# Values and output projection of an attention block as three fp32r products of split operands

**Profiler page.** The page is one execution under the profiler, slowest core; times in us unless marked ns, Lnnn a source line. Parts: engine busy times, 40 slices in busy tenths (PEclk is TensorE's granted clock), DMA queues, the critical chain, the costliest instruction groups (busy, mean ns, idle before and its releaser), DMA issues.

```text
span 393.9 us, 9614 instructions
## 1 busy us (share of the span) xinstructions
PE 347.4 (88%) x3339; PEld 302.5 (77%) x3339; DVE 296.0 (75%) x552; ACT 196.5 (50%) x474; POOL 107.6 (27%) x176
## 2 busy tenths in 40 slices
PE   4979898889999999999965029999999999999992
PEld 2657666778788877788744019999999999999991
DVE  1964788888888888888885915687878788787880
ACT  1562255555555555555542013565757565665640
POOL 4541523322222222210000240142424243425221
PEclk9999999999999999999996557999999999999998
DMA  6472159910000000000004098566666575754100
GB/s 180 142 250 61 32 182 349 345 50 26 25 24 24 24 24 24 24 24 25 28 25 134 18 315 316 196 216 204 224 198 229 185 260 161 254 166 149 54 0 0
DMA packets 24998, 50.88 MB, mean 129 GB/s; under 512 B 2207, under 2 KB 15240, under 8 KB 24848
## 3 DMA queue, kind: packets, MB, share of 16 engines
q1 hardware_dynamic: 21351, 42.15, 32.6%
q0 software_dynamic: 2816, 7.64, 5.8%
q10 hardware_dynamic: 808, 0.79, 0.6%
HBM read 44.37 MB, written 7.21 MB: 131 GB/s over the span
## 4 chain that ended last, share of the span: by engine, by line
PE 73%; DVE 12%; DMA 4%; ACT 3%; issue 3%; POOL 3%; SPq 1%; DVEq 0%; POOLq 0%; ACTq 0%
PE bank L1022 19%; PE bank L1035 15%; PE bank L881 5%; PE bank L835 5%; PE bank L847 4%; PE bank L960 4%; PE bank L910 4%; DMA work<-token_rows,from_row 3%; PE bank L967 3%; PE bank L922 3%; ACT experts L608 3%; DVE w_ring L1215 2%; PE bank L841 2%; DVE smax L1208 2%; PE bank L755 2%
## 5 line engine op out<-in xcount | busy, mean ns | idle before, releaser
L1022 PE MATMUL bank<-work,w_ring 128*128 128x128 f32 x704 | 84.1, 279 | 0.0
L1022 PEld LDWEIGHTS bank<-work,w_ring 128*128 128x128 f32 x704 | 82.6, 196 | 0.0
L720 ACT ACTIVATE w_up<-experts 128x1024 fp32r x42 | 42.1, 1050 | 49.6 <-PE bank L1035 40.1
L732 ACT ACTIVATE work<-bank,b1T 128x128 f32<-128x128 f32 x176 | 49.8, 365 | 25.3 <-PE bank L1022 25.3
L680 ACT ACTIVATE w_ring<-w_ring 114x456 f32<-114x456 f32 x64 | 36.3, 582 | 33.5 <-DVE w_ring L1215 33.3
L1371 DVE TENSOR_TENSOR w_low<-experts,w_up 128x1024 fp32r<-128x1024 f32 x42 | 49.4, 1218 | 0.7 <-issue 0.6
L1035 PE MATMUL bank<-w_up,act_up 128*128 128x256 f32 x168 | 49.3, 293 | 0.0
L558 POOL DMA_INDIRECT work<-token_rows,from_row x22 | 23.2, 1055 | 95.2 <-DVE work L1384 91.0
L1035 PE MATMUL bank<-w_up,act_low 128*128 128x256 f32 x168 | 47.5, 282 | 0.0
L1035 PE MATMUL bank<-w_low,act_up 128*128 128x256 f32 x168 | 47.4, 282 | 0.0
L1208 DVE TENSOR_REDUCE smax<-bank 114x4 f32<-114x456 f32 x64 | 38.6, 623 | 3.5 <-PE bank L910 3.3
(11 more groups left out here) (163 smaller groups left out, 595.9 us busy)
## 6 DMA issues: line engine op xcount, KB each, us to landing
w_ring<-in_L_ffn_w_dram SPq DMA_DIRECT2D x22, 1024.0 KB, 5.0
experts<-in_L_ffn_w_dram SPq DMA_DIRECT2D x8, 1024.0 KB, 12.4
token_rows<-work SPq DMA_DIRECT2D x16, 228.0 KB
experts<-in_x_dram SPq DMA_DIRECT2D x3, 576.0 KB, 6.9
rows_room<-in_txt_dram SPq DMA_DIRECT2D x1, 1232.0 KB
attn_w<-in_L_ffn_b_dram SPq DMA_DIRECT2D x1, 1024.0 KB, 6.3
experts<-in_L_tok_W_proj_dram ACTq DMA_DIRECT2D x2, 384.0 KB, 5.7
experts<-in_L_attn_w_attn_dram SPq DMA_DIRECT2D x1, 768.0 KB, 4.5
```

The source lines that it names most:

```text
L720: act.activation(w2_up[:, part, :], w2_sb[:, bass.ds(e, 1), part, :], ACT.Copy)\
L732: ins = act.activation(actT[:, par, c, :], bank[2 * par + c // 4][:, c % 4 * 128:(c % 4 + 1) * 128], ACT.Gelu, bias=b1T[:, bass.ds(e * FC ...
L1022: ins = pe.matmul(bank[2 * par + n][:, j * 128:(j + 1) * 128], w1_now[:, slot, c, f * 128:(f + 1) * 128], blkT[:, par, c, :], start=(c == ...
```

**Old kernel.**

| what | value |
|---|---|
| median of three runs | 397.17 us (396.31 to 399.38) |
| profiled execution, its own time | 395.84 us |
| its span | 393.9 us |
| busy share: TensorE, VectorE, ScalarE, GpSimd | 88%, 75%, 50%, 27% |
| 130 to 140 us: TensorE, VectorE, ScalarE, GpSimd busy | 10.00, 8.63, 5.69, 1.93 us |
| values / output projection in the chain of a steady step (2 fp32 matmuls, 4 records) | 0.87 us each |
| spacing of the fp32r matmuls 128x128 by 128x256 of L1035, back to back at 320 us | 0.12 us (23 in 2.7 us) |
| first scores of attention on TensorE; first row maximum on VectorE | 45.81 us; 47.49 us |
| ScalarE's copies of the last two transposed weights (L619) | from 36.81 us, 1.08 us together |
| granted clock of TensorE at 24 to 208 us; at 208 to 212; at 212 to 216 | 1.00; 0.72; 0.50 |

**Task.**

```python
h = tokens(x)                              # 16 images, 36 patches + 1 class token, 256 wide
h = concatenate([h, txt], axis=1)          # 16 x 114 x 256, float32
# attention, 16 heads of 16
qkv = einsum('btc,oc->bto', layernorm(h), w_attn)
q, k, v = split(qkv, 3)
attn = softmax(where(mask, -inf, q @ k.T * DK ** -0.5))
h = h + einsum('btc,oc->bto', (attn @ v), w_proj)
# experts: the one of 8 with the largest logit
logits = layernorm(h).reshape(-1, 256) @ gate_w
e = argmax(logits)
h = h + softmax(logits)[e] * (gelu(x @ w1[e] + b1[e]) @ w2[e] + b2[e])
```

**Patch.** Three operands of attention are split in an upper part, rounded to fp32r, and a lower part, the difference: the transposed normalised rows, the attention output and the two weights. ScalarE writes the upper parts, GpSimd the lower parts; the value projection and the output projection become three products each. The weight parts are computed once, ahead of GpSimd's first layer norm. The output projection is moved behind the router logits in TensorE's order. The buffers of the experts' parts hold the new parts.

```diff
+            def lower_w(n, whole, up, low):
+                pool.wait_ge(wT_upper, n + 1)
+                pool.tensor_tensor(low, whole, up.bitcast(F32), ALU.subtract).then_inc(wT_split, 1)
+
+            def lower_xnT(n, par):
+                pool.wait_ge(xnT_upper, n + 1)
+                if not early(n, 2):
+                    pool.wait_ge(v_ps, n - 1)
+                pool.tensor_tensor(xnT_low[:, par], xnT[:, par], xnT_up[:, par].bitcast(F32), ALU.subtract)\
+                    .then_inc(xnT_split, 1)
+
+            def lower_oT(b):
+                pool.wait_ge(oT_upper, b + 1)
+                if not early(b, 1):
+                    pool.wait_ge(proj_ps, b)
+                pool.tensor_tensor(oT_low, oT, oT_up.bitcast(F32), ALU.subtract).then_inc(oT_split, 1)
+
+            lower_w(0, w_attnT[:, :, 2 * E:3 * E], wv_up, wv_low)
+            lower_w(1, w_projT, wp_up, wp_low)
             ln1_rstd(0)
             ln1_rstd(1)
             tile_rstd(TILES - 2)
             ln1_rstd(2)
             tile_rstd(TILES - 1)
+            lower_xnT(0, 0)
             pool.wait_ge(xn_ready, 2)
...
                 if ahead is not None:
                     pool.wait_ge(xnT_ps, s + 1)
                     normalise(ahead, par)
+                if n is not None:
+                    lower_xnT(n, 1 - par)
+                if b is not None:
+                    lower_oT(b)
...
             for g in range(4):
                 keep_wT(g)
+                if g >= 2:
+                    up = (wv_up, wp_up)[g - 2]
+                    whole = (w_attnT[:, :, 2 * E:3 * E], w_projT)[g - 2]
+                    act.wait_ge(wT_copied, g + 1)
+                    act.activation(up, whole, ACT.Copy).then_inc(wT_upper, 1)
...
-                act.activation(xnT[:, par, :, :], V[:, E:E + EC * T].rearrange("p (k t) -> p k t", k=EC),
-                               ACT.Copy).then_inc(xnT_copied, 1)
+                source = V[:, E:E + EC * T].rearrange("p (k t) -> p k t", k=EC)
+                act.activation(xnT[:, par, :, :], source, ACT.Copy).then_inc(xnT_copied, 1)
+                act.activation(xnT_up[:, par], source, ACT.Copy).then_inc(xnT_upper, 1)
+
+            def upper_oT(b):
+                act.wait_ge(o_done, b + 1)
+                if not early(b, 1):
+                    act.wait_ge(proj_ps, b)
+                act.activation(oT_up, oT, ACT.Copy).then_inc(oT_upper, 1)
...
                     act.activation(x2T[:, :, :], OX[:, 0:EC * T].rearrange("p (k t) -> p k t", k=EC),
                                    ACT.Copy).then_inc(x2T_copied, 1)
+                if b is not None:
+                    upper_oT(b)
                 if f is not None:
                     exponentiate(0)
...
             def project_v(n, par):
-                for k in range(EC):
-                    ins = pe.matmul(V[0:T, 0:E], xnT[:, par, k, :], w_attnT[:, k, 2 * E:3 * E],
-                                    start=(k == 0), stop=(k == EC - 1))
+                pe.wait_ge(xnT_upper, n + 1)
+                pe.wait_ge(xnT_split, n + 1)
+                if early(n, 1):
+                    pe.wait_ge(wT_split, 2)
+                terms = ((xnT_up, wv_up), (xnT_up, wv_low), (xnT_low, wv_up))
+                for i, (x_part, w_part) in enumerate(terms):
+                    for k in range(EC):
+                        ins = pe.matmul(V[0:T, 0:E], x_part[:, par, k, :], w_part[:, k, :],
+                                        start=(i == 0 and k == 0), stop=(i == 2 and k == EC - 1))
                 ins.then_inc(v_ps, 1)
+
+            def project_out(b):
+                pe.wait_ge(oT_upper, b + 1)
+                terms = ((oT_up, wp_up), (oT_up, wp_low), (oT_low, wp_up))
+                for i, (o_part, w_part) in enumerate(terms):
+                    if i == 2:
+                        pe.wait_ge(oT_split, b + 1)
+                    for k in range(EC):
+                        ins = pe.matmul(O[0:T, PROJ:PROJ + E], o_part[:, k, :], w_part[:, k, :],
+                                        start=(i == 0 and k == 0), stop=(i == 2 and k == EC - 1))
+                ins.then_inc(proj_ps, 1)
...
                     project_qk(n, 1 - par)
-                if b is not None:
-                    pe.wait_ge(o_done, b + 1)
-                    for k in range(EC):
-                        ins = pe.matmul(O[0:T, PROJ:PROJ + E], oT[:, k, :], w_projT[:, k, :],
-                                        start=(k == 0), stop=(k == EC - 1))
-                    ins.then_inc(proj_ps, 1)
...
                     ins.then_inc(logit_ps, 1)
+                if b is not None:
+                    project_out(b)
                 if f is not None:
                     probs_T(0)
```

More of the change, by code:

```diff
@@ L151, in fusion_program, with halves @@
         w2_low = sb("w2_low", [128, FC, E], F32R)
+        wv_up, wp_up = w2_up[:, 0:EC, :], w2_up[:, EC:2 * EC, :]
+        wv_low, wp_low = w2_low[:, 0:EC, :], w2_low[:, EC:2 * EC, :]
+        def halves(room):
+            flat = room[:, :, :].rearrange("p c s -> p (c s)")
+            pairs = flat[:, 0:2 * EC * T].rearrange("p (s k t) -> p s k t", s=2, k=EC)
+            return pairs, flat[:, 2 * EC * T:3 * EC * T].rearrange("p (k t) -> p k t", k=EC)
+        xnT_up, oT_up = halves(act_up)
+        xnT_low, oT_low = halves(act_low)
         attn_w = sb("attn_w", [128, EC * 3 * E + EC * E])
@@ L273, in fusion_program @@
         xnT_copied = sem("xnT_copied")
+        xnT_upper = sem("xnT_upper")
+        xnT_split = sem("xnT_split")
+        oT_upper = sem("oT_upper")
+        oT_split = sem("oT_split")
+        wT_upper = sem("wT_upper")
+        wT_split = sem("wT_split")
         qk_ps = sem("qk_ps")
@@ L536, in _ @@
             tile_rstd(TILES - 1)
+            lower_xnT(0, 0)
             pool.wait_ge(xn_ready, 2)
             def attention(s, par):
-                ahead, b = entry(s + 2), entry(s - 1)
+                ahead, n, b = entry(s + 2), entry(s + 1), entry(s - 1)
                 if ahead is not None:
@@ L667, in attention @@
             def attention(s, par):
-                f, n, m, r = entry(s), entry(s + 1), entry(s + 2), entry(s - 2)
+                f, n, m, b, r = entry(s), entry(s + 1), entry(s + 2), entry(s - 1), entry(s - 2)
                 def copy_pT(g):
```

**Effect.** Run time went up by 2.0%.

The kernel with the change took 404.98 us in the median (403.52 to 406.12, four executions) against 397.1 us before: 1.0196 times the time, with a 95% interval of 1.0145 to 1.0247. The forecast was 400.6 us with a range up to 404.0 us.

What follows compares the result with a forecast made beforehand. Steady steps were taken as bound by the loop over VectorE, ScalarE, transposes and scores, not TensorE's load. 397.2 + 3.6 (start) - 0.5 = 400.3, plus a little for the clock: 400.6 us, range 397 to 404.

Steps and rivals of the forecast that it cites:

- The steady steps: Attention's repeated steps: bound by the loop over VectorE and ScalarE, at most 0.06 us a step, under 1 us over 14.
- The saving itself: TensorE in each attention step: values and output projection from 0.87 to 0.70 us each, 0.34 us less to do.
- GpSimd's subtraction of the two weight parts: Ahead of GpSimd's first layer norm: about 1.2 us per 128x512 part, GpSimd free at 40.5 instead of 39.5 us.
- The first value projection was to wait: Start of attention: waits for a subtraction behind GpSimd's last reciprocal root; at 43.77 us before, now ready about 48.3 us.
- These waits: Start of attention: first row maximum moves from 47.49 to about 51.1 us, 3.6 us later.
- plus a little for the clock: Addition for a possible drop of TensorE's clock for some microseconds; takes the sum from 400.3 to 400.6 us.
- the gap of over 4 us ahead of the value projection: TensorE's gap at the start of attention, which may also drop its clock for some microseconds.
- the end of attention stays about even: Last part of attention: about no change, since the logits move ahead of the projection.

**Why the prediction missed: the clock was priced too low.**

**Main cause.** The change lengthened the way to the first scores of attention: the 15 steps gained 0.66 us, the start lost 6.4 us. Between VectorE's first layer-norm statistics and the first row maximum the kernel took 15.13 us, against 8.73 us before. New waits for GpSimd's subtractions made 3.75 us of that, and the lower clock of TensorE behind them 2.65 us. With the start put back (weight parts later, the first two value projections in fp32) the kernel took 400.02 us instead of 404.98 us, so 5.0 of the 7.9 us.

**What was right.**
- The steady steps were forecast to gain at most 0.06 us each although TensorE is shown busy all the time, since the loop over VectorE and ScalarE took 6.67 us in a step without projections and 6.73 us with them. The 15 steps took 149.65 us instead of 150.31 us, 0.04 us a step on average, and a settled one 9.72 us instead of 9.78 us. Five more kernels with the split value projection, one of them with the fp32 output projection of before, took 149.52 to 149.54 us. The Trainium skill, Perfetto Trace Analysis, Identifying the Most-Contended Engine, says that the busy share of matmuls is a poor measure of how close a kernel is to its roofline, because they are pipelined. The trace agrees that it is a poor measure: with 10.00 of 10 us busy before, cheaper matmuls brought 0.04 us a step. The saving itself was put too high at 0.34 us a step. Read from start to start, the value projection with the four transposes ahead of it went from 1.28 to 1.11 us, as forecast, but the output projection only from 0.87 to 0.81 us; and the twelve transposes of probabilities behind the value projection grew from 1.18 to 1.43 us, with a wait for ScalarE's exponentials (medians of eight steps).
- GpSimd's subtraction of the two weight parts was to cost 1.0 us on the chain. Measured from the first statistics, GpSimd's first reciprocal root came 1.79 us later instead of 0.72 us: 1.07 us. They took 2.50 us for two, as forecast.
- The first value projection was to wait for GpSimd's lower part of the normalised rows, ready at 48.3 us. It was ready at 49.02 us, in an execution that was 0.62 us later from the first statistics on.
- These waits were to bring the first row maximum 3.6 us later. With TensorE kept at work in its gaps by matmuls that nobody reads, and every wait left in, the start took 12.48 us, 3.75 us over before.

**Where it failed.** The step was "plus a little for the clock": a fall of the clock was seen as possible, and priced at 0.3 us. It was worth 2.65 us in the start (15.13 us, against 12.48 us with TensorE kept at work), and 3.7 us in the medians, 404.98 against 401.31 us, of which 1.0 us stays unexplained. The place was wrong as well. The prediction looked at the gap of over 4 us ahead of the value projection; the clock fell at 44 us, before that gap, behind the idle time that the weight parts had opened ahead of the first transposes (1.54 us against 0.41 us). With the first value projection in fp32, so without its wait, it still fell, but came back at 48 us. TensorE lost 1.5 us by that (from the query and key projection to the scores 5.42 us against 3.89 us), and the first row maximum 0.9 us beyond the 1.07 us of the weight parts, as before the change it had waited for VectorE's last scaling and not for the scores. With the value projection's wait behind the fall, the clock stayed low over the masks and scores, whose 16 matmuls took 1.88 us instead of 1.04 us. No run has that long wait without the gap ahead of it, so whether it alone would drop the clock is not shown.

The second miss was "the end of attention stays about even". The profiled execution lost 1.75 us there, since the clock fell ahead of the last row sums (1.75 us against 0.98 us). In the traces where it fell only behind them the end took 16.49 to 16.76 us, 0.4 to 0.6 us over before; the other 1.1 to 1.4 us of the 1.75 us go with the early fall, 0.77 us of them in the row sums. Six more matmuls in TensorE's idle time of the last full step, with the start put back, gave 397.99 us against 400.02 us; the intervals overlap and the clock fell behind the row sums in both traces, so the 2.0 us are neither settled nor traced to the clock. That the change makes the clock fall early there isn't shown: it also fell early, at 205 us, with the start and the output projection put back as before. There it was back at 208.4 us, and the end took 16.81 us.

With 2.65 us for the clock at the start in place of 0.3 us, the sum gives 403.0 us, still 2 us short. The end's 1.75 us would bring it to 404.7 us, near the 404.98 us measured; but that size comes from one execution, the slowest of four, so this closing of the sum is an estimate.

**Still open.** The best kernel, with the start put back and TensorE awake at the end, is at 1.0037 times the time before (1.0014 to 1.0059), not under it. 0.62 us of that is VectorE's slowed operation at the start. Behind the rank matmuls the traces of the changed kernels have 180.5 to 183.4 us, that of before 180.0 us, with the same instructions. TensorE's waits there for gathered blocks of tokens come to 7.2 us before, 9.3 us with the change and 7.9 to 10.1 us in the other traces. No run isolated that, and with one trace of each kernel it is not shown that the change brings it.

**What to carry to other kernels.**

Price a change by the loop that closes last, not by the engine shown busy: if one step lacks the work in question and takes as long, a cheaper version of it brings nothing. Look at what new preparation does ahead of the first iteration, where nothing hides it, above all on an engine that already sits on the chain, and keep preparation out of its program until the first iteration is under way. A new gap on TensorE cost here its length and then the half clock on what followed; the short gap just before the long one counted too, and both could be filled with matmuls that nobody reads to see what the clock alone costs.

**What the runs showed of the hardware.**

- The granted clock fell after less idleness than expected: at 44.1 us, behind 41.1 to 43.6 us, in which TensorE was busy for 0.4 us only and no single gap was longer than 1.6 us. Before, the same place had idle stretches of 0.41 and 0.62 us and stayed at full speed. With the first value projection in fp32, TensorE worked without a gap from 43.87 us on; the clock fell all the same at 44.7 us and was back at 48.2 us.
- At the end of attention, the point where it fell differed between kernels whose instructions there are the same: counted from the last full step's first row maximum, 2.8 us with the start kept awake, 3.7 us with the change, 11.2 us with the start put back and 12.0 us with the first value projection in fp32. So one trace of one execution is not enough for that stretch.
- VectorE's 96x256 operation with two operands from SBUF took 0.48 us alone, 0.76 us with the last 0.5 us of a GpSimd operation and the start of the next beside it, and 1.38 us with most of one, all of the next and the start of a third. Reciprocals and row maxima that read PSUM kept their 1.57 and 0.62 us in the steps, where GpSimd has more to do with the change. The Trainium skill, SBUF — State Buffer, Who interferes with whom, says that a VectorE instruction with two SBUF inputs contends with a GpSimd instruction that reads SBUF, and one with at most one SBUF input outside the two-port modes doesn't; the trace agrees with both.
